# A latent cross-attention and expert kernel: head pairs multiplied out inside an unrolled item loop instead of ahead of it, and keys prepared batch by batch between items

## The chip, the core and the metric

The kernel runs on one core of a Trainium2 chip. The metric is device time in microseconds. Three timed runs of the kernel before gave 537.89 us as the median (537.79 to 538.76). An engine's instructions run in the order written; between engines the kernel waits on semaphores by hand. Engine names here are those of the profile: PE (TensorE), DVE (VectorE), ACT (ScalarE), POOL (GpSimd) and SP (SyncE, which here only starts DMAs).

## The reference, cut to what matters

Only the first block of the model is touched. `x` is 4 batches of 256 latents, `ctx` 4 batches of 512 tokens, each 128 wide; there are 16 heads of width 64.

```python
# block 0, attention (heads, dim_head = 16, 64; scale = dim_head ** -0.5)
x   = layer_norm(ctx, ln_m_g, ln_m_b)          # the tokens
lat = layer_norm(latents, ln_l_g, ln_l_b)      # the latents: a layer norm of the block's layer norm
q   = lat @ Wq
k, v = split(concat([x, lat], axis=1) @ Wkv)
attn = softmax(einsum('bhid,bhjd->bhij', q, k) * scale)
out  = einsum('bhij,bhjd->bhid', attn, v) -> (b, m, heads * dim_head)
return out @ Wout                              # added to the latents
# then: a top-2-of-8 expert layer, a second attention with a causal mask, a second expert layer, layer norms
```

## The kernel before

**Weights of a head are multiplied out.** For a head h the kernel needs A = Wq_h Wk_h^T and B = Wv_h Wout_h, both 128 x 128, so that scores are `lat A keys^T` and the output is `attn keys B`. Two heads are one pair p, and there are 8 pairs. `weights_T(p)` lets PE transpose the pair's three weight tiles into a PSUM bank and ACT copy them to `wqkvT`; `weights_AB(p)` makes the four products in float32. Each product is kept as two float16 numbers, high and low: ACT rounds it (`ab_all`, L483), DVE subtracts (L782). Every matrix of the attention is split in this way, and a product takes three float16 matmuls (high x high, high x low, low x high).

**Keys.** The 6 tiles of a batch (4 of tokens, 2 of latents) are normalised by DVE from `bn_stats`, with the inverse square root taken by POOL as a power (L320). For batches 1 to 3 POOL also applies the layer norm's gain and offset (L372, L377). The result `kvf` is needed in two forms: with tokens on the partitions (`kvh` by ACT L464, `kvl` by POOL L344), for `attn keys`; and transposed (`kth`, `ktl`: PE `keys_T`, ACT L470, DVE L792), for the scores.

**All of that is ahead of the items.** The 8 pairs, three batches of keys and the statistics of the fourth come before the first item in every engine's order; the fourth batch's transposes stand in item 0.

**Items.** An item n is a head and a batch: 64 in all, `n % 4` the batch, `n // 4` the head. For each of its two halves j of 128 queries: PE scores (L1247, 6 matmuls), DVE row maximum (L832), ACT exponential with the row sum (L494), ACT high part (L502), POOL low part (L340), and SP transposes both parts by a DMA (L276) into one of four slots of `ptT`. Three items later (`LAG = 3`) PE multiplies with the keys (`attend`, L1263 to L1265, 18 matmuls), ACT and DVE split the result (`yh`, `yl`), PE applies B (`project`, L1278 to L1280), and DVE adds to the latents (L850). The queries of item n+1 (L1222 to L1224, then ACT L474 and DVE L797) are made during item n. The order on each engine is written by hand; items 8 to 55 stand in a hardware loop of 8 items a turn, the first and the last 8 are written out. At the start of a head POOL copies its A and B from `ab_all` to `ab` (L329, L335).

**SP's queue.** SP starts the weights of the first two pairs, those of the other six when `x` has landed, eleven small loads, `w_in` (2 MB, one DMA) and then, in items 0 to 7, one 256 KB piece of `w_out` behind each item's transposes. In items 56 and 57 two such loads stand, in item 58 eight small ones (`b2d`).

## Time and profile before

| | us |
|---|---|
| median of three timed runs | 537.89 |
| the profiled execution: its own time | 537.83 |
| the profiled execution: span, first to last instruction | 535.8 |

| engine | busy in the span, us | share |
|---|---|---|
| PE | 485.8 | 91% |
| DVE | 400.1 | 75% |
| ACT | 374.1 | 70% |
| POOL | 271.5 | 51% |

The span starts with the preparation; the first scores of item 0 start at 42.61 us and those of item 3 at 58.79 us. From there to about 341 us the items run, and the rest is the expert layers and the second attention. "Granted clock" is the TensorE clock as a share of 2.4 GHz: 1.00 or 0.50 at any time, so a mean between them says how much of a stretch ran at each.

### The profile page before, as it was taken

Reading aid. Unit: us, or ns where it says so; the run is one execution under the profiler, and the core shown is the slowest. Engines: PE = TensorE matmul, PEld = TensorE weight load, DVE = VectorE, ACT = ScalarE, POOL = GpSimd, SP = SyncE. Lnnn points to the kernel's source line nnn. Section 1 sums busy time; section 2 is a strip of 40 time slices with the busy share of each in tenths; the row PEclk is TensorE's granted clock in tenths of the full one; section 3 lists DMA queues with packets and bytes.
Section 4 is the critical chain, followed back from the end, with each engine's and each line's share of the span. In section 5 each row is a group of like instructions: output and inputs, shape, how many; then the busy total and the mean of one; then the engine's idle time right before and its main releaser. Section 6 shows DMA issues by size and latency. Waiting matters only on the chain.

```text
span 535.8 us, 12552 instructions
## 1 busy us (share of the span) xinstructions
PE 485.8 (91%) x4149; PEld 372.3 (69%) x4149; DVE 400.1 (75%) x1063; ACT 374.1 (70%) x728; POOL 271.5 (51%) x232
## 2 busy tenths in 40 slices
PE   4456799999999999999999998899899699999993
PEld 4344577777777777777777776695568576777763
DVE  1995477777777777777777766467978779999998
ACT  2345898998989989989899987635644643455561
POOL 2576887777767777777777776512710200000002
PEclk9567999999999999999999999998999989999999
DMA  8450999999999999999999999900000201111001
GB/s 197 128 164 0 201 232 209 207 191 170 173 171 170 173 171 175 170 168 174 172 175 175 165 207 166 191 7 2 0 2 2 77 3 41 42 40 39 1 1 41
DMA packets 216355, 64.16 MB, mean 120 GB/s; under 512 B 201744, under 2 KB 212864, under 8 KB 216320
## 3 DMA queue, kind: packets, MB, share of 16 engines
q1 hardware_dynamic: 212064, 61.62, 59.6%
q10 hardware_dynamic: 4256, 2.10, 1.7%
q8 instruction: 19, 0.31, 0.2%
q14 instruction: 16, 0.13, 0.1%
HBM read 12.84 MB, written 0.52 MB: 25 GB/s over the span
## 4 chain that ended last, share of the span: by engine, by line
PE 71%; DVE 15%; DMA 4%; issue 3%; ACT 3%; POOL 2%; SPq 1%; ACTq 1%; DVEq 0%
PE ps L1247 20%; PE ps L1263 7%; PE ps L1265 7%; PE ps L1264 7%; PE ps L1172 3%; PE ps L1522 2%; PE ps L1524 2%; PE ps L1523 2%; PE ps L1507 2%; PE ps L1509 2%; PE ps L1508 2%; DMA ptT<-phl 2%; DMA ctx_sb<-in_ctx 2%; DVE early L771 1%; PE ps L1323 1%
## 5 line engine op out<-in xcount | busy, mean ns | idle before, releaser
L340 POOL TENSOR_TENSOR phl<-probs,phl 128x768 f16<-128x768 f32 x128 | 210.3, 1643 | 79.8 <-ACT phl L502 79.5
L832 DVE TENSOR_REDUCE neg_max<-ps 128x1 f32<-128x768 f32 x128 | 121.9, 953 | 38.3 <-PE ps L1247 37.6
L494 ACT ACTIVATE probs<-ps,neg_max 128x768 f32<-128x768 f32 x128 | 115.5, 903 | 18.7 <-DVE neg_max L832 16.6
L502 ACT CAST phl<-probs 128x768 f16<-128x768 f32 x128 | 106.5, 832 | 12.7 <-DMA ptT<-phl 7.2
L1247 PE MATMUL ps<-kv,qkh 128*128 128x512 f16 (+1 forms) x512 | 104.8, 327 | 6.4 <-ACT probs L494 6.4
L1263 PE MATMUL ps<-ptT,kv 128*128 128x256 f16 x384 | 104.7, 273 | 5.1 <-issue 3.5
L1265 PE MATMUL ps<-ptT,kv 128*128 128x256 f16 x384 | 104.7, 273 | 0.0
L1264 PE MATMUL ps<-ptT,kv 128*128 128x256 f16 x384 | 104.7, 273 | 0.0
L320 POOL TENSOR_TENSOR rstd<-var_e,minus_half 128x4 f32<-128x4 f32 (+2 forms) x13 | 14.2, 1089 | 160.6 <-DVE var_e L720 160.5
L1247 PEld LDWEIGHTS ps<-kv,qkh 128*128 128x128 f16 x512 | 47.3, 98 | 26.4 <-issue 4.3
L1247 PE MATMUL ps<-kv,qkl 128*128 128x512 f16 (+1 forms) x256 | 62.9, 327 | 0.0
L657 ACT ACTIVATE ptT<-ps,b1c 128x512 f32<-128x512 f32 x64 | 41.5, 686 | 26.2 <-PE ps L1509 19.2
L837 DVE TENSOR_TENSOR yl<-ps,yh 128x256 f16<-128x256 f32 x64 | 27.2, 424 | 43.6 <-ACT yh L506 43.6
L1263 PEld LDWEIGHTS ps<-ptT,kv 128*128 128x128 f16 x384 | 37.6, 98 | 16.9 <-issue 6.1
L850 DVE SCALAR_TENSOR_TENSOR x_cur<-ps,rden,x_cur 128x128 f32<-128x128 f32 x128 | 39.0, 346 | 11.8 <-DVE rden L843 10.2
L1522 PE MATMUL ps<-w2Th,ab_all 128*128 128x128 f16 x256 | 43.7, 219 | 1.4 <-DVE ptT L1088 1.4
L1524 PE MATMUL ps<-w2Th,ab_all 128*128 128x128 f16 x256 | 43.7, 219 | 0.0
L1523 PE MATMUL ps<-w2Tl,ab_all 128*128 128x128 f16 x256 | 43.7, 219 | 0.0
L1079 DVE TENSOR_TENSOR ab_all<-ptT,ab_all 128x512 f16<-128x512 f32 x64 | 41.1, 683 | 0.0
L1265 PEld LDWEIGHTS ps<-ptT,kv 128*128 128x128 f16 x384 | 37.6, 98 | 4.4
L1264 PEld LDWEIGHTS ps<-ptT,kv 128*128 128x128 f16 x384 | 37.6, 98 | 4.3
L1247 PEld LDWEIGHTS ps<-kv,qkl 128*128 128x128 f16 x256 | 25.2, 98 | 16.8 <-issue 0.3
(189 smaller groups left out, 963.1 us busy)
## 6 DMA issues: line engine op xcount, KB each, us to landing
ptT<-phl SPq DMA_TRANSPOSE x128, 3.8
w<-in_L_ffn_w_out SPq DMA_DIRECT2D x8, 256.0 KB, 3.5
w1n<-in_L_ffn_w SPq DMA_DIRECT2D x8, 256.0 KB, 2.9
w2n<-in_L_ffn_w SPq DMA_DIRECT2D x8, 256.0 KB, 3.1
ctx_sb<-in_ctx ACTq DMA_DIRECT2D x4, 256.0 KB, 9.4
w<-in_L_xattn_Wkv SPq DMA_DIRECT2D x1, 768.0 KB, 10.4
x_cur<-in_x ACTq DMA_DIRECT2D x1, 512.0 KB, 5.2
w<-in_L_xattn_Wq SPq DMA_DIRECT2D x1, 384.0 KB, 9.4
```

What stands on the lines that cost most here:

```text
L340: pool.tensor_tensor(lo, probs[:, j, :], hi, ALU.subtract).then_inc(probs_low_ready, 1)
L494: nc.scalar.activation(probs[:, j, :], S_PS[j][:, 0:NK], ACT.Exp, bias=neg_max[:, j:j + 1], accum_out=den[:, 2 * (k % 8) + j, :]).then_inc ...
L502: nc.scalar.copy(phl[:, k % 2, j, 0:NK], probs[:, j, :]).then_inc(probs_high_ready, 1)
L657: nc.scalar.activation(hf[:, f, :], bank(hidden_bank(g, f)), ACT.Gelu, bias=b1c[:, s, f:f + 1]).then_inc(gelu_ready, 1)
L832: nc.vector.tensor_reduce(neg_max[:, j:j + 1], S_PS[j][:, 0:NK], op=ALU.max, axis=AX.X, negate=True).then_inc(max_ready, 1)
L1247: last = mm(S_PS[j][:, lo:hi], w[:, k % 2, q], keys[:, b, lo:hi], start=start, stop=w is qkl, skip_group_check=True)
L1263: mm(y, kvh[:, b, i, :], ph, start=i == 0, stop=False, skip_group_check=True)
L1264: mm(y, kvh[:, b, i, :], pl, start=False, stop=False, skip_group_check=True)
L1265: last = mm(y, kvl[:, b, i, :], ph, start=False, stop=i == KT - 1, skip_group_check=True)
L1522: mm(o, hh[:, c, f, tok], w2Th[:, s, w], start=f == 0, stop=False)
L1523: mm(o, hh[:, c, f, tok], w2Tl[:, s, w], start=False, stop=False)
L1524: last = mm(o, hl[:, c, f, tok], w2Th[:, s, w], start=False, stop=f == FT - 1)
```

## The change

- The pairs are taken into the item loop. Pair 0 is made first; pair p's transposes stand in item 8(p-1)+1 and its products in item 8(p-1)+4 (for p = 1 in items 1 and 2). `ab` holds two pairs; `ab_all` and POOL's copies out of it are gone. The products share PSUM bank 7 with `project`.
- Keys of batch n+1 are transposed, and those of batch n+2 normalised, during item n. PE transposes the normalised tile; ACT applies gain and offset as it reads PSUM (now `ln_cols`, one number per partition) and casts the high part, DVE subtracts. The form with tokens on the partitions comes from one DMA transpose of `kth` and `ktl` together (`keys_back`). POOL has no part in this but the inverse square root. The latents' second norm is folded into one power: var * (1 + eps) + eps^2.
- In items 0 to 2 an item's second scores follow its first directly, and `queries_high(n+1)` stands behind `probs_high(n, 1)`, not ahead of item n's exponentials.
- The item loop is written out 64 times on every engine; no hardware loop is left in it.
- Loads: `x` is split in two; the contexts of batches 1 to 3 move from ACT's to SP's queue. The eleven small loads come after item 4's transposes, `w_in` in 8 pieces in items 5 to 12, `w_out` in items 13 to 20.

The core of the diff:

```diff
 # SP
-            sp.wait_ge(w_rest_loaded, 48)
-            ... small loads, w_in_sb in one load ...
+            pair_weights(0, 1, w_first_loaded)
+            load(sp, x_cur[:, QT:NT, :], ..., x_loaded[1])
+            for b in range(1, B):
+                load(sp, ctx_sb[:, b, :, :], ctx_v[:, b, :, :], ctx_loaded[b])
+            sp.wait_ge(ctx_loaded[1], 16)
+            pair_weights(1, NPAIR, w_rest_loaded)
+            def keys_back(b):
+                sp.wait_ge(keysT_high_ready, 2 * b + 2)
+                sp.wait_ge(keysT_low_ready, 2 * b + 2)
+                sp.dma_start_transpose(kv[:, 0, b, :, :]..., kv[:, 1, b, :, :]...).then_inc(kv_landed[b], 16)
...
+            keys_back(0)
             for n in range(ITEMS):
+                if n + 1 < B:
+                    keys_back(n + 1)
                 probs_T(n)
-                if n < E:
-                    load(sp, w_out_sb[:, n, :], A["L0_ffn_w_out"][n], w_out_loaded)
+                if n == B:
+                    small_loads()
+                if B < n <= B + E:
+                    load(sp, w_in_sb[:, n - B - 1, :, :], w_in_v[:, n - B - 1, :, :], w_in_loaded)
+                if B + E < n <= B + 2 * E:
+                    load(sp, w_out_sb[:, n - B - E - 1, :], A["L0_ffn_w_out"][n - B - E - 1], w_out_loaded)
 # ACT
+            def keys_T(b):
+                for k, (lo, hi) in enumerate(KEY_PARTS):
+                    act.wait_ge(keysT_made, 2 * b + k + 1)
+                    g = 2 - 2 * k
+                    nc.scalar.activation(early[:, b * NK + lo:b * NK + hi], KEYS_PS[k], ACT.Identity,
+                                         bias=ln_cols[:, g + 1:g + 2], scale=ln_cols[:, g:g + 1]).then_inc(keysT_copied, 1)
+                for k, (lo, hi) in enumerate(KEY_PARTS):
+                    act.wait_ge(keysT_copied, 2 * b + k + 1)
+                    nc.scalar.copy(kth[:, b, lo:hi], early[:, b * NK + lo:b * NK + hi]).then_inc(keysT_high_ready, 1)
...
+            for n in range(B - 1):
+                exponentials(n, 0)
+                keys_T(n + 1)
+                probs_high(n, 0)
+                exponentials(n, 1)
+                probs_high(n, 1)
+                if n in pairs_T:
+                    pair_T(pairs_T[n])
+                queries_high(n + 1)
+                if n in pairs_AB:
+                    pair_AB(pairs_AB[n])
 # DVE
+            for n in range(B - 1):
+                maximum(n, 0)
+                maximum(n, 1)
+                keys_low(n + 1)
+                if n + 2 < B:
+                    key_stats(n + 2)
+                queries_low(n + 1)
+                if n + 2 < B:
+                    normalise_keys(n + 2)
+                if n in pairs_AB:
+                    pair_AB_low(pairs_AB[n])
 # PE
-            with pe.Fori(1, ITEMS // 8 - 1) as p:
-                for k in range(8):
-                    item(p * 8 + k, k, p * 2)
...
+            for n in range(B - 1, ITEMS):
+                scores(n, 0)
+                if n in pairs_T:
+                    pair_T(pairs_T[n])
+                if n in pairs_AB:
+                    pair_AB(pairs_AB[n], 0)
+                if n + 1 < ITEMS:
+                    queries(n + 1)
+                if n in pairs_AB:
+                    pair_AB(pairs_AB[n], 1)
+                if n >= LAG:
+                    attend(n - LAG, 0)
+                scores(n, 1)
+                if n >= LAG:
+                    attend(n - LAG, 1)
+                if n > LAG:
+                    project(n - LAG - 1)
```

Three places in the engines' orders. First ACT, from its first work on PSUM to the first `qkh` (the queries of item 0). Before: copies of pair weights (L460), rounded products (L483), keys (L470, L464), of which the first rows are

```order
L460 COPY wqkvT<-ps 128x384 x2
L483 CAST ab_all<-ps 128x4x128
L460 COPY wqkvT<-ps 128x384
L483 CAST ab_all<-ps 128x4x128
L470 CAST kv<-ps 128x512
L470 CAST kv<-ps 128x256
L464 CAST kv<-early 128x768
```

and now all that precedes item 0's queries, then item 0's first exponential with batch 1's keys behind it:

```order
L416 COPY wqkvT<-ps 128x384
L421 CAST ab<-ps 128x4x128
L428 ACTIVATE early<-ps,ln_cols 128x256
L428 ACTIVATE early<-ps,ln_cols 128x512
L432 CAST kv<-early 128x256
L432 CAST kv<-early 128x512
L438 ACTIVATE qkh<-ps 128x256
L444 ACTIVATE probs,den<-ps,neg_max 128x768
L428 ACTIVATE early<-ps,ln_cols 128x256
L428 ACTIVATE early<-ps,ln_cols 128x512
L432 CAST kv<-early 128x256
L432 CAST kv<-early 128x512
```

Before, 23 rows stand between ACT's table load and its first `qkh`; now 6 do, and the four key operations of batches 1 to 3 stand inside items 0 to 2.

Second PE, in item 9, where the scores are followed by the transposes of pair 2 (L1103, ident,w), then by the queries of item 10 (L1157) and `attend` (L1191):

```order
L1173 MATMUL ps<-kv,qkl 128x512
L1173 MATMUL ps<-kv,qkl 128x256
L1103 MATMUL ps<-ident,w 128x128 x3
L1157 MATMUL ps<-kv,ab 128x256
L1158 MATMUL ps<-kv,ab 128x256
L1159 MATMUL ps<-kv,ab 128x256
L1191 MATMUL ps<-ptT,kv 128x256
```

Three transposes are new there; in item 12 the four products (L1134, L1135) stand around the queries in the same way.

Third SP. Before, behind the weight loads stood all small loads and `w_in`, and then the first transposes of probabilities (L276):

```order
L212 DMA qk1w<-in_L_xattn_k_w 128x128
L212 DMA qk1w<-in_L_xattn_gate_w 128x128
L212 DMA w_in_sb<-in_L_ffn_w_in 128x32x128
L276 DMA_TRANSPOSE ptT<-phl 128x12x128 x2
L212 DMA w<-in_L_ffn_w_out 128x512
```

and now the small loads stand between the transposes of item 4 and those of item 5:

```order
L290 DMA_TRANSPOSE ptT<-phl 128x12x128 x6
L214 DMA small<-in_L_ffn_w_gate 8x128
L214 DMA small<-in_L_ffn_router_w 8x128
L214 DMA b1n<-in_L_ffn_b 32x128
L214 DMA rows<-in_L_xattn_norm_w 128x128
L214 DMA rows<-in_L_xattn_gate_b 128x128
L214 DMA rows<-in_L_ffn_ln_w 128x128
L214 DMA rows<-in_L_ffn_ln_b 128x128
L214 DMA rb_row<-in_L_ffn_router_b 128x8
L214 DMA qk1w<-in_L_xattn_q_w 128x128
L214 DMA qk1w<-in_L_xattn_k_w 128x128
L214 DMA qk1w<-in_L_xattn_gate_w 128x128
```

Eleven loads moved from ahead of all transposes to the middle of them.

## Rows read from the trace of the kernel before

**Rows 1.** The chain of waits, shares by engine.
```profile
PE 71%; DVE 15%; DMA 4%; issue 3%; ACT 3%; POOL 2%; SPq 1%; ACTq 1%; DVEq 0%
```
**Rows 2.** Stages: us, length, busy of PE, PEld, DVE, ACT, POOL, PEclk, DMA share, GB/s.
```profile
13.50:40.70 27.20, 13.85 (x85) 10.69 (x86) 26.53 (x96) 10.76 (x21) 17.75 (x19) 0.63 0.49 142
...
157.60:194.20 36.60, 36.60 (x314) 28.52 (x312) 26.14 (x57) 33.28 (x64) 27.21 (x21) 1.00 0.93 172
...
304.00:340.60 36.60, 33.48 (x283) 25.51 (x282) 23.67 (x51) 29.47 (x56) 24.40 (x18) 1.00 1.06 187
```
**Rows 3.** Timeline, a steady item: start us, us, engine, line, operation [idle before].
```profile
173.47 0.81 PE L1247 MATMUL ps<-kv,qkh 128*128 128x512 f16 x4
174.95 0.95 DVE L832 TENSOR_REDUCE neg_max<-ps 128x1 f32<-128x768 f32 x1
175.37 0.38 ACT L474 ACTIVATE qkh<-ps 128x256 f16<-128x256 f32 x1
175.81 0.41 DVE L797 SCALAR_TENSOR_TENSOR qkl<-ps,qkh 128x256 f16<-128x256 f32 x1
176.01 0.90 ACT L494 ACTIVATE probs<-ps,neg_max 128x768 f32<-128x768 f32 x1 [0.26 <-DVE neg_max L832]
177.10 0.83 ACT L502 CAST phl<-probs 128x768 f16<-128x768 f32 x1
```
**Rows 4.** Timeline, the start, DVE and ACT.
```profile
6.00 0.49 DVE L712 BATCH_NORM_STATS2 stats<-x_cur 128x6 f32<-128x128 f32 x2 [6.00 <-DMA x_cur<-in_x]
7.36 0.87 DVE L712 BATCH_NORM_STATS2 stats<-ctx_sb 128x6 f32<-128x128 f32 x4 [0.87 <-DMA ctx_sb<-in_ctx]
8.26 0.51 DVE L718 BATCH_NORM_AGGREGATE mv<-stats 128x2 f32<-128x6 f32 x6
11.72 0.58 ACT L483 CAST ab_all<-ps 128x512 f16<-128x512 f32 x1 [0.45 <-PE ps L1203]
```
**Rows 5.** Timeline, keys and pairs being prepared, all engines.
```profile
20.50 0.48 ACT L460 COPY wqkvT<-ps 128x384 f32<-128x384 f32 x1 [8.20 <-PE ps L1172]
21.85 1.11 DVE L771 TENSOR_SCALAR early<-ctx_sb,mv,rstd 128x128 f32<-128x128 f32 x4
22.02 1.43 POOL L320 TENSOR_TENSOR rstd<-var_e,minus_half 128x6 f32<-128x6 f32 x1 [1.81 <-DVE var_e L720]
23.07 1.63 DVE L771 TENSOR_SCALAR early<-x_cur,mv,rstd 128x128 f32<-128x128 f32 x2
45.60 0.86 ACT L470 CAST kv<-ps 128x512 f16<-128x512 f32 x2 [2.28 <-PE ps L1172]
49.03 0.82 ACT L464 CAST kv<-early 128x768 f16<-128x768 f32 x1
```
**Rows 6.** Timeline of PE at the half clock, first scores and transposes.
```profile
42.61 1.46 PE L1247 MATMUL ps<-kv,qkh 128*128 128x512 f16 x4
43.86 0.85 PE L1247 MATMUL ps<-kv,qkl 128*128 128x512 f16 x2
44.50 1.40 PE L1172 MATMUL ps<-ident,early 128*128 128x128 f32 x6
```
**Rows 7.** Timeline of PE at the full clock, four float32 transposes and what follows.
```profile
345.07 0.60 PE L1172 MATMUL ps<-ident,w 128*128 128x128 f32 x4
345.51 0.22 PE L1278 MATMUL ps<-ab,yh 128*128 128x128 f16 x1
```
**Rows 8.** Timeline, item 3's first scores.
```profile
58.79 0.81 PE L1247 MATMUL ps<-kv,qkh 128*128 128x512 f16 x4 [1.01 <-ACT probs L494]
```
**Rows 9.** SP's queue: the first of eleven small loads, `w_in` behind them, and `b2d`.
```profile
19.53 0.34 SPq L212 DMA_DIRECT2D small<-in_L_ffn_w_gate  x1
24.79 0.78 SPq L212 DMA_DIRECT2D w_in_sb<-in_L_ffn_w_in  x1
323.98 3.13 SPq L212 DMA_DIRECT2D b2d<-in_L_ffn_b  x8
```
**Rows 10.** ACT's waits for DMA, 50 to 130 us: us, times, longest.
```profile
ACT phl L502 <- DMA ptT<-phl: 1.9, 3, 1.1
```

More of the change, by code:

```diff
@@ L14 @@
 NPAIR = HEADS // 2
-FIRST_PAIRS = 2
 WARM_UP = 28
@@ L522, in _ @@
-            for k in range(8):
-                item(k, k, first=True)
-            with act.Fori(1, ITEMS // 8 - 1) as p:
-                for k in range(8):
-                    item(p * 8 + k, k)
-            for k in range(8):
-                item(ITEMS - 8 + k, k, last=k == 7)
+                nc.scalar.copy(yh[:, n % 2, :], Y_PS[n % 2]).then_inc(attended_high_ready, 1)
+            pair_T(0)
+            pair_AB(0)
+            act.wait_ge(ln_loaded, 64)
+            keys_T(0)
+            queries_high(0)
@@ L795, in queries_low, with key_stats, latents, latents_variance @@
-            def queries_low(n, k):
+            def key_stats(b, split=False):
+                lat, tok = slice(b * KT + CT, (b + 1) * KT), slice(b * KT, b * KT + CT)
+                def latents():
+                    dve.wait_ge(x_loaded[min(b, 1)], 16)
+                    for j in range(QT):
+                        stats_of(x_cur[:, QT * b + j, :], b * KT + CT + j)
+                def latents_variance():
+                    return nc.vector.tensor_scalar(var_e[:, lat], mv[:, lat, 1], 1.0 + LN_EPS, LN_EPS * LN_EPS, ALU.mult, ALU.add)
+                def tokens():
+                    dve.wait_ge(ctx_loaded[b], 16)
+                    for i in range(CT):
+                        stats_of(ctx_sb[:, b, i, :], b * KT + i)
+                def aggregate(part):
+                    for i in range(part.start, part.stop):
+                        step(nc.vector.bn_aggr(mv[:, i, :], stats[:, i, :]))
+                latents()
+                if split:
+                    settle()
+                    aggregate(lat)
+                    settle()
+                    latents_variance().then_inc(key_var_ready, 1)
+                tokens()
+                settle()
+                aggregate(tok if split else slice(tok.start, lat.stop))
+                settle()
+                if not split:
+                    latents_variance().then_inc(key_var_ready, 1)
+                nc.vector.tensor_scalar(var_e[:, tok], mv[:, tok, 1], LN_EPS, None, ALU.add).then_inc(key_var_ready, 1)
@@ L1239, in scores @@
+            def scores(n, j):
+                b = n % B
                 if j == 0:
@@ L1281, in project @@
+                    last = mm(o, yl[:, n % 2, q], bw[:, 0, :], start=False, stop=True)
                 last.then_inc(projected_made, 1)
[L1283 to L1299 removed]
@@ L1301, in _ @@
-            pe.wait_ge(pair_wT_copied, NPAIR)
-            for k in range(8):
-                item(k, k, 0, first=True)
-            with pe.Fori(1, ITEMS // 8 - 1) as p:
-                for k in range(8):
-                    item(p * 8 + k, k, p * 2)
-            for k in range(8):
-                item(ITEMS - 8 + k, k, HEADS - 2, last=k == 7)
+            pair_T(0)
+            pair_AB(0, 0)
+            pair_AB(0, 1)
+            keys_T(0)
+            queries(0)
+            for n in range(B - 1):
+                scores(n, 0)
+                scores(n, 1)
+                keys_T(n + 1)
+                if n in pairs_T:
+                    pe.wait_ge(pair_ab_low_ready, 1)
+                    pair_T(pairs_T[n])
+                if n in pairs_AB:
+                    pair_AB(pairs_AB[n], 0)
+                queries(n + 1)
+                if n in pairs_AB:
+                    pair_AB(pairs_AB[n], 1)
@@ new lines, in _ @@
+            for n in range(B - 1, ITEMS):
+                scores(n, 0)
+                if n in pairs_T:
+                    pair_T(pairs_T[n])
+                if n in pairs_AB:
+                    pair_AB(pairs_AB[n], 0)
+                if n + 1 < ITEMS:
+                    queries(n + 1)
+                if n in pairs_AB:
+                    pair_AB(pairs_AB[n], 1)
+                if n >= LAG:
+                    attend(n - LAG, 0)
+                scores(n, 1)
+                if n >= LAG:
+                    attend(n - LAG, 1)
+                if n > LAG:
+                    project(n - LAG - 1)
```

537 lines of the change are left out of this document (195 added, 342 removed).

## The prediction

> **What bounds the kernel now.** I read the chain of waits first: PE holds 71% of it, DVE 15% [rows 1]. The stages say where each has its part. While the items run PE is busy all the time: 36.60 of 36.60 us for eight items, so an item takes 36.6 / 8 = 4.575 us [rows 2]. ACT is close behind with 33.28 us. In one steady item ACT waits once, 0.26 us for the row maximum [rows 3]. Whatever is added to PE there is paid in full; what is added to ACT is hidden only as far as PE is lengthened with it. Ahead of the items no engine is full but DVE, 26.53 of 27.20 us, and PE stands at a mean granted clock of 0.63 [rows 2]. Item 0's first scores start at 42.61 us [rows 6] and item 3's at 58.79 [rows 8], after which PE runs on. So the change trades preparation under DVE's bound for work between items, and I settle two things: when item 3 now starts, and what is added to the PE-bound stretch behind it. Nothing behind item 63 changes in kind.
>
> **When item 0 starts.** DVE could begin when 512 KB of `x` had landed at 6.00, and the tokens of batch 0 were there at 7.36 [rows 4]. Now 128 KB of `x` and a quarter of the context lead, with half the weights beside them: I estimate 4 and 5.5 us from those two rows. Tokens' statistics 0.87, four of the six aggregations in 0.51 (0.35), the variance about 0.2 [rows 4], POOL's root below 1.43 [rows 5]: 8.2 us. In DVE's order the low parts of pair 0 come next. PE's 28 warm-up transposes end at about 6.4 in the timeline; three transposes 0.45, the copy 0.48 [rows 5], four products 0.7, the rounding 0.58 [rows 4], the subtraction 0.7, with hand-overs of 0.1: 9.6. Six normalisations 1.11 + 0.6 [rows 5]: 11.3. Four transposes at the half clock, 1.40 / 6 = 0.23 each [rows 6]: 12.2. ACT's Identity of 512 columns, by 0.86 for 512 and 256 [rows 5], 0.55; the cast of 256, by 0.82 for 768, 0.35: 13.1. DVE meanwhile makes batch 1's statistics (0.49 + 0.87 + 0.51 + two variances = 2.3, to 13.65) and only then the low latents, 0.35: 14.0. Queries 0.9 at the half clock, `qkh` 0.38, `qkl` 0.41 [rows 3] with hand-overs: item 0 starts at about 16.0 us, 26.6 before its old time. Bounds 14.5 (loads as early as their order allows) and 18.5 (contexts 1 to 3, now on SP, share the engines with batch 0).
>
> **How long items 0 to 2 take.** Before, PE could start item n+1 while ACT was in item n's second half: three items took 58.79 - 42.61 = 16.2 us. Now `queries_high(n+1)` is last on ACT, so an item is a closed chain. Scores to maximum: 174.95 - 173.47 = 1.48 us [rows 3]; at the half clock the six matmuls take 44.71 - 42.61 = 2.10 [rows 6], so 2.44. Maximum 0.95, hand-over 0.11. Then ACT: exponential to next 177.10 - 176.01 = 1.09, keys 0.86 + 0.95 and gaps = 1.95, high part 0.88, second exponential 1.09, high part 0.88, `qkh` 0.38 [rows 3, 5]. Then 0.1, `qkl` 0.41, 0.1. Sum 9.4 us at the full clock. At the half clock 0.96 more ahead and about 0.65 in which ACT waits for the late transposes: 11.05. Item 1 has pair 1's copy besides, 0.48 [rows 5]; pair 1's rounding lies behind item 2's `qkh` and costs nothing. Three items: 28.7 to 33.6 us. DVE's other work in them (statistics 2.3, low keys 0.9) lies beside ACT's 6.3. Its 1.7 us of normalisation stands ahead of the next maximum, 0.15 us more than the 1.48 it has; and it can be slowed: two tiles took 1.63 us where four had taken 1.11 [rows 5]. I add 0.3 and, for that, up to 2. Value 32.0, from the half clock's side, since PE works only some 6 us of 11 there. The stretch with such gaps had 0.63 [rows 2].
>
> Item 3 starts at 16.0 + 32.0 = 48.0 where it started at 58.79: **-10.8 us**. Bounds: 14.5 + 29.0 = 43.5 (-15.3), and 18.5 + 33.9 + 2 = 54.4 (-4.4).
>
> The clock above was read from the granted clock of [rows 2]. The Trainium skill says in "TensorE: Matmul & The Clock Gate", "What's actually happening", that the throttled state is the default and that activity releases it, which speaks against spreading PE's work thin. By that rule alone, all three items at the half clock, the sum below would be 33.9 - 32.0 = 1.9 us more; by full-clock rows alone 3.0 less.
> Of the slow normalisation the Trainium skill, "SBUF — State Buffer", "SBUF: two separate sides", says that VectorE and GpSimd share a port pair as an exclusive lock and that the loser waits for the whole instruction. The trace agrees so far: two tiles 1.63 us. By that rule each of two normalisations could stand behind one of POOL's subtractions, about +1 us on the sum.
>
> **What is added behind item 3.** Six pairs, three transposes and four products each. Four float32 transposes of 128 columns take 345.51 - 345.07 = 0.44 us [rows 7], 0.11 each; seven 0.77, and 0.1 for two switches: 0.87. Six times: **+5.2 us**. ACT gets 0.48 + 0.58 a pair against 8 x 0.26 = 2.1 us of waiting in eight items and the PE time just added, so it hides. `project` waits for the copy or the low parts out of bank 7, about 2 us later than these are ready. Bounds: 4.6 (six times 0.77) and, if ACT's 1.06 came in series each time, 11.0.
>
> SP: the eleven small loads took 24.79 - 19.53 = 5.3 us of its queue [rows 9] and now stand ahead of item 5's transposes. ACT's `probs_high(7)` is behind the landing of those. Read across the timeline of a steady item, SP is idle about 1 us between transposes and ACT needs a landing some 2.8 us after it, so 5.3 - 1.0 - 2.8 = 1.5 reaches ACT and at most that PE: **+1.5 us**. The eight 256 KB loads that stood one to an item before gave ACT 1.9 us of waits [rows 10] with PE full after; `w_in` in eight such pieces I cost at nothing more. Bounds: 0, and dearly: `b2d` held SP for 3.13 us [rows 9] and PE lost 36.60 - 33.48 = 3.1 us in that stretch [rows 2], a price of one for one, so 5.3 and, for `w_in`'s pieces at 0.6 us each, 4.8: 10.1.
>
> The PE-bound stretch may open at the half clock, until activity lifts it. Before, PE's scores ran at it from 42.61 for about 3 us [rows 6], half of which is lost time: 0 to 2 us, **+1.0**.
>
> The written-out loop I cost at nothing: at its turns PE had no gap, 36.60 of 36.60 [rows 2]. POOL loses work, but in [rows 2] it is busy 27.21 of 36.60 and bounds nothing.
>
> Sum: -10.8 + 5.2 + 1.5 + 1.0 = -3.1 us. The profiled execution took 537.83 us for a span of 535.8, and stands 0.06 under the median. So 534.7 us.
>
> **The rivals.**
> *SP's queue decides (slower).* Loads put among the transposes delay them by as much as they occupy SP. Price 10.1 instead of 1.5: -10.8 + 5.2 + 10.1 + 1.0 = +5.5, 543.3 us. It decides as soon as the queue costs over 4.6. For it: `b2d`'s one for one. Against it: `b2d` came behind two items with two large loads each, and single loads were absorbed.
> *The first items stay short (much faster).* Full clock, early loads: -15.3 + 5.2 + 1.5 = -8.6, 529.2 us. For it: most of this chain is ACT and DVE, whose durations are known. Against it: PE's sparse work, and DVE's fixed order.
> *Preparation only changes place (no change).* The start comes at 18.5 and the items take 33: item 3 at 51.5, -7.3 + 5.2 + 1.5 + 1.0 = +0.4, 538.2 us. For it: DVE and ACT have the same tiles to do, now behind one another.
> That loads come no earlier, so that item 0's start hardly moves, is the far end of the last one; 1.2 MB less ahead of batch 0 speaks against it.
>
> **How the numbers follow.** 0.2% is about 1.1 us, what a measurement can tell here. Forecast 0.48 (532 to 537.5), the short items 0.22, only moved 0.14, SP's queue 0.16. Faster: all of the short items, 0.44 of the forecast, 0.04 of the moved: 0.70. Same: 0.04 and 0.08, 0.12. Slower: 0.02 and 0.16, 0.18. The range goes from 529.2 to halfway into the queue's price: 529 to 540.5.
>
> **What would show it.** Item 0's first scores at 14.5 to 18.5 us. Item 3's first scores at 45 to 51, with three nearly equal items of 9.5 to 11.5 us in which ACT's row is keys, high, exponential, high, queries without a gap. Six places with 0.8 to 0.9 us more PE time, and eight-item stretches of 37.5 us. In items 7 to 9 an ACT wait for the DMA of `ptT` of 1 to 2 us. The forecast is wrong if item 3 starts after 52, if PE has gaps behind the pair's places, or if that DMA wait is over 4 us.

## The result and the profile after

The changed kernel takes 551.1 us as the median of four runs (549.98 to 554.04), the kernel before 538.05 beside it (537.79 to 538.76): a ratio of 1.0249 [1.0206, 1.0292]. It is 13 us slower, where 3 us less was forecast, and it lies outside the range of 529 to 540.5.

Two lines of the page of the changed kernel: the busy times, and the granted clock in 40 slices.

```profile
PE 496.3 (90%) x4149; PEld 373.3 (68%) x4149; DVE 401.3 (73%) x1045; ACT 378.1 (69%) x732; POOL 243.3 (44%) x181
PEclk8766998999999999999999999998999999999999
```

The span grew by 12.7 us (548.5 against 535.8). The chain of waits does not tell why: its shares, with PE at 59%, add up to only 82% of the span, since it was followed back no further than about 100 us, so they can't be set against [rows 1]. The stretch from item 3's start to item 63's tells more. Here it is before and then in the changed kernel (stretch, us, busy us of PE, PEld, DVE, ACT and POOL with their instruction counts, granted clock, DMA share, GB/s):

```profile
58.79:336.30 277.51, 274.63 (x2334) 213.34 (x2335) 195.31 (x414) 248.40 (x479) 204.35 (x150) 1.00 0.99 181
51.14:350.40 299.26, 290.20 (x2400) 221.44 (x2401) 203.26 (x420) 255.46 (x489) 194.59 (x119) 0.99 0.89 177
```

PE is busy for 15.6 us more and idle for 9.1 us instead of 2.9: it got more work than was forecast, and it was made to wait. The timeline of the changed kernel's PE gives the starts of items 0 to 3 (start, us, engine, line, operation, idle before); the scores are line 1173 now.

```profile
17.30 1.44 PE L1173 MATMUL ps<-kv,qkh 128*128 128x512 f16 x4 [0.98 <-DVE qkl L743]
26.66 1.00 PE L1173 MATMUL ps<-kv,qkh 128*128 128x512 f16 x4 [2.83 <-DVE qkl L743]
39.28 1.44 PE L1173 MATMUL ps<-kv,qkh 128*128 128x512 f16 x4 [2.89 <-DVE qkl L743]
51.14 1.23 PE L1173 MATMUL ps<-kv,qkh 128*128 128x512 f16 x3 [1.36 <-ACT qkh L438]
```

Item 0 starts at 17.30, 25.3 us sooner than in [rows 6]; item 3 at 51.14, 7.65 sooner than in [rows 8]. From there I followed the start of every item. An item is again 4.575 us, except these (in us over that pitch):

| place | what is there | extra |
|---|---|---|
| item 3 | PE still at the half clock | 1.3 |
| items 8, 9, 12 | small loads' delay; pair 2's transposes and products | 1.4 + 4.5 + 2.15 = 8.0 |
| items 17, 25, 33, 41, 49 | transposes of pairs 3 to 7 | 5 x 1.0 |
| items 20, 28, 36, 44, 52 | products of pairs 3 to 7 | 5 x 2.0 |
| item 62 | `b2d` | 0.4 (before: 2.6) |

So 24.7 us are added behind item 3, 3.0 of the old stalls are gone, and from item 63's start to the end it is 198.1 us instead of 199.5 (198.1 to 199.9 over the versions below, so this may be scatter): -7.65 + 24.7 - 3.0 - 1.4 = +12.7.

Where a pair's 3.0 us go stands in the same timeline of PE, with one row of DVE (the accumulation of the item before):

```profile
164.97 0.61 DVE L769 SCALAR_TENSOR_TENSOR x_cur<-ps,rden,x_cur 128x128 f32<-128x128 f32 x2
165.73 0.52 PE L1103 MATMUL ps<-ident,w 128*128 128x128 f32 x3 [0.47 <-DVE x_cur L769]
...
179.49 0.49 PE L1173 MATMUL ps<-kv,qkl 128*128 128x512 f16 x2
180.45 0.46 PE L1134 MATMUL ps<-wqkvT 64*128 64x128 f32 x2 [0.47 <-DVE x_cur L769]
180.75 0.38 PE L1135 MATMUL ps<-w,wqkvT 64*128 64x128 f32 x2
181.06 0.28 PE L1157 MATMUL ps<-kv,ab 128*128 128x256 f16 x1
...
181.49 0.49 PE L1134 MATMUL ps<-wqkvT 64*128 64x128 f32 x2
181.82 0.38 PE L1135 MATMUL ps<-w,wqkvT 64*128 64x128 f32 x2
182.13 0.28 PE L1191 MATMUL ps<-ptT,kv 128*128 128x256 f16 x1
```

Both places stand right behind the item's first scores and write PSUM bank 7, which DVE is still reading: PE stops until L769 is through. The two matmuls of the scores' last row would let the next one begin 0.32 us behind the row's start, at 179.81, so 0.64 us are lost before the products begin. And each of the four products is two matmul records: two products take 0.61 us (180.45 to 181.06), the other two 0.64 (181.49 to 182.13) and 0.10 ahead of them, 2.0 us with the wait. At the transposes it is 0.64 + 0.35 = 1.0.

The waits of PE between 60 and 345 us in the changed kernel (us in total, times, longest) hold nothing else of size:

```profile
PE ps L1103 <- DVE x_cur L769: 4.6, 6, 2.3
PE ps L1134 <- DVE x_cur L769: 3.0, 6, 0.6
PE ps L1191 <- issue: 1.2, 1, 1.2
```

The longest, 2.3, is at item 9, and the 1.2 is in item 8. The timeline of SP, ACT and PE there:

```profile
66.75 0.52 SPq L214 DMA_DIRECT2D small<-in_L_ffn_w_gate  x1
71.31 0.43 SPq L214 DMA_DIRECT2D qk1w<-in_L_xattn_gate_w  x1
71.84 4.07 SPq L290 DMA_TRANSPOSE ptT<-phl  x2
75.96 0.58 SPq L214 DMA_DIRECT2D w_in_sb<-in_L_ffn_w_in  x1
...
76.65 0.83 ACT L452 CAST phl<-probs 128x768 f16<-128x768 f32 x1 [2.56 <-DMA ptT<-phl]
78.01 0.27 PE L1191 MATMUL ps<-ptT,kv 128*128 128x256 f16 x1 [1.24 <-issue]
82.20 0.83 ACT L452 CAST phl<-probs 128x768 f16<-128x768 f32 x1 [1.32 <-DMA ptT<-phl]
84.68 0.52 PE L1103 MATMUL ps<-ident,w 128*128 128x128 f32 x3 [2.26 <-DVE x_cur L769]
```

The small loads hold SP from 66.75 to 71.74, and ACT then waits twice for a transpose. In item 8 PE waits itself: its `attend` needs item 5's second transpose, which was issued at 74.42 and landed at 77.92. In item 9 the lateness comes to PE through DVE's accumulation. There PE stands from 82.25 to 84.68, and just behind that it runs at the half clock (two of item 9's `attend` matmuls, 0.21 us apart instead of 0.11, and the stretch at the half clock, columns as above):

```profile
85.53 0.42 PE L1191 MATMUL ps<-ptT,kv 128*128 128x256 f16 x1
85.74 0.42 PE L1192 MATMUL ps<-ptT,kv 128*128 128x256 f16 x1
85.18:88.59 3.41, 3.41 (x17) 2.12 (x15) 0.65 (x2) 2.58 (x5) 2.21 (x2) 0.50 1.13 236
```

PE is busy for all of these 3.41 us at a granted clock of 0.50 and so gets through half as much, which costs 1.7 us. The loads' share of the 8.0 us, 8.0 - 3.15 (pair 2 at the price of run 1, 1.0 + 2.15) = 4.9, is therefore not one delay handed on: about 3.2 us are waits of PE (1.4 in item 8, 1.8 in item 9 beyond a pair's usual 0.64), and 1.7 us are the half clock.

Last, items 1 and 2, which took 12.62 and 11.86 us where item 0 took 9.36. Timeline of all engines in item 1:

```profile
26.12 1.32 POOL L341 TENSOR_TENSOR rstd<-var_e,minus_half 128x6 f32<-128x6 f32 x1 [10.10 <-DVE var_e L713]
27.41 3.23 POOL L346 TENSOR_TENSOR phl<-probs,phl 128x768 f16<-128x768 f32 x2
27.48 3.25 DVE L725 TENSOR_SCALAR early<-x_cur,mv,rstd 128x128 f32<-128x128 f32 x2 [0.92 <-POOL rstd L341]
30.65 1.10 DVE L725 TENSOR_SCALAR early<-ctx_sb,mv,rstd 128x128 f32<-128x128 f32 x4
31.67 1.81 DVE L750 TENSOR_REDUCE neg_max<-ps 128x1 f32<-128x768 f32 x2
32.65 0.90 ACT L444 ACTIVATE probs<-ps,neg_max 128x768 f32<-128x768 f32 x1 [6.55 <-DVE neg_max L750]
```

DVE's two tiles of latents last exactly as long as POOL's two subtractions beside them, 1.66 us a tile against 1.64 us a subtraction. The row maximum stands behind them on DVE, and ACT waits 6.55 us for it.

### The profile page after: what moved, and what is told of

It is laid out like the page before. It is cut to its first block, busy times and chain, and to the rows that moved or that the text cites. A ratio compares the mean times of both kernels' runs of the same rounds, so it can differ in the third digit from the quotient of the medians.

```text
span 548.5 us, 11779 instructions
## 1 busy us (share of the span) xinstructions
PE 496.3 (90%) x4149; PEld 373.3 (68%) x4149; DVE 401.3 (73%) x1045; ACT 378.1 (69%) x732; POOL 243.3 (44%) x181
## 4 chain that ended last, share of the span: by engine, by line
PE 59%; DVE 11%; ACT 5%; issue 3%; POOL 2%; DMA 2%; DVEq 0%; ACTq 0%; POOLq 0%
PE ps L1173 15%; PE ps L1191 6%; PE ps L1193 6%; PE ps L1192 6%; PE ps L1103 3%; ACT probs L444 3%; PE ps L1462 2%; PE ps L1463 2%; PE ps L1464 2%; PE ps L1447 2%; PE ps L1449 2%; PE ps L1448 2%; DMA ptT<-phl 2%; PE ps L1263 1%; DVE mid L1010 1%
## 5 line engine op out<-in xcount | busy, mean ns | idle before, releaser
L1173 PE MATMUL ps<-kv,qkh 128*128 128x512 f16 (+1 forms) x512 | 108.7, 337 | 8.1 <-DVE qkl L743 6.7
L1191 PE MATMUL ps<-ptT,kv 128*128 128x256 f16 x384 | 105.5, 275 | 2.6 <-issue 1.4
L1173 PEld LDWEIGHTS ps<-kv,qkh 128*128 128x128 f16 x512 | 48.5, 100 | 30.1 <-ACT qkh L438 9.5
L1173 PE MATMUL ps<-kv,qkl 128*128 128x512 f16 (+1 forms) x256 | 64.7, 335 | 0.0
L1191 PEld LDWEIGHTS ps<-ptT,kv 128*128 128x128 f16 x384 | 37.8, 98 | 15.1 <-issue 3.3
L1462 PE MATMUL ps<-w2Th,mid 128*128 128x128 f16 x256 | 43.7, 219 | 2.6 <-DVE ptT L1019 1.4
L1464 PE MATMUL ps<-w2Th,mid 128*128 128x128 f16 x256 | 43.7, 219 | 0.0
L769 DVE SCALAR_TENSOR_TENSOR x_cur<-ps,rden,x_cur 128x128 f32<-128x128 f32 x128 | 39.1, 347 | 6.3 <-issue 0.4
L1463 PE MATMUL ps<-w2Tl,mid 128*128 128x128 f16 x256 | 43.7, 219 | 0.0
L456 ACT CAST yh<-ps 128x256 f16<-128x256 f32 x64 | 23.8, 371 | 26.5 <-PE ps L1193 26.4
L1010 DVE TENSOR_TENSOR mid<-ptT,mid 128x512 f16<-128x512 f32 x64 | 41.2, 686 | 0.0
```

Source lines behind the costliest of these rows:

```text
L1010: nc.vector.tensor_tensor(hl[:, c, f, :], hf[:, f, :], hh[:, c, f, :], ALU.subtract).then_inc(units_low_ready, 1)
L1173: last = mm(S_PS[j][:, lo:hi], w[:, n % 2, q], keys[:, b, lo:hi], start=start, stop=w is qkl, skip_group_check=True)
L1191: mm(y, kvh[:, b, i, :], ph, start=i == 0, stop=False, skip_group_check=True)
L1462: mm(o, hh[:, c, f, tok], w2Th[:, s, w], start=f == 0, stop=False)
L1463: mm(o, hh[:, c, f, tok], w2Tl[:, s, w], start=False, stop=False)
L1464: last = mm(o, hl[:, c, f, tok], w2Th[:, s, w], start=False, stop=f == FT - 1)
```

## The experiments

The theory after this reading: four causes, each local. (a) The loads among the transposes delay SP and reach PE one for one. (b) A pair's PE work costs 1.6 us, not 0.87, and (c) its place adds a wait on bank 7. (d) In items 1 and 2 DVE's normalisation is held by POOL's subtractions. The rival to (a) is that pair 2's wait makes the delay, to (b) and (c) that pairs are cheap and something else stands at their items, to (d) that the chain statistics, root, normalisation, transposes sets the pitch anyway. All times are medians; the kernel before took 537.85, 538.29 and 538.59 in the three groups of runs (1 to 4, 5 to 8, 9 and 10).

**1. The small loads ahead of the items.**

```diff
+            small_loads()
             keys_back(0)
...
-                if n == B:
-                    small_loads()
```

> The changed kernel with the eleven small loads put ahead of all transposes again (SP is idle there from 11.1 to 16.3 us); everything else as changed. Theory (SP's queue): the 5.1 us they took behind item 4 delayed item 5's transposes, ACT waited 2.56 and 1.32 us for their landing, and that is what lengthened item 8 by 1.4 and item 9 by 3.5 us beyond the other items with transposes of a pair. Without them item 8 takes 4.58 and item 9 5.6 us, and the whole is about 5 us faster than the changed kernel (546). Rival (the pieces of w_in and DMA traffic do it, not the small loads): items 8 and 9 stay within 1 us of what they are, 550 us.

545.81 us, 1.0148 [1.0123, 1.0173] of before, 5.3 below the changed kernel. Item 8 is back at 4.58, item 9 at 5.57 like every transposing item, ACT no longer waits for a DMA between 60 and 110 us, and the clock stays at 1.00 there. The pieces of `w_in` are still there, so alone they cost nothing. PE's wait at pair 2 falls to that of the others:

```profile
81.08 0.52 PE L1102 MATMUL ps<-ident,w 128*128 128x128 f32 x3 [0.47 <-DVE x_cur L768]
```

**2. A pair's PE work behind the first `attend`.** The same work in another place in the item; ACT's copy goes behind the exponential.

```diff
 # PE, item n
+                if n + 1 < ITEMS:
+                    queries(n + 1)
+                if n >= LAG:
+                    attend(n - LAG, 0)
                 ... pair_T / pair_AB ...
-                if n + 1 < ITEMS:
-                    queries(n + 1)
-                if n >= LAG:
-                    attend(n - LAG, 0)
```

> The changed kernel with the pair's transposes and products moved behind the first half of attend on PE (both products together), and ACT's copies of them behind the item's first exponential. Theory (the bank): PE's extra 1.0 us in an item with transposes is 0.64 of waiting until DVE has read bank 7 plus 0.35 of work; that of an item with products, 2.0 us, is the same wait plus 1.25 of work plus 0.1. Both waits vanish, 6 x 1.28 = 7.7 us less than the changed kernel (543.4), with items of 4.93 and 5.9 to 6.0 us. Rival (ACT is the bound, its 1.06 us a pair push the exponentials, and PE's wait only shows it): less than 2 us gained, PE waits appear at the scores instead.

543.15 us, 1.0097 [1.0068, 1.0125], 8.0 below the changed kernel. Item 28's timeline on PE now:

```profile
176.33 0.27 PE L1193 MATMUL ps<-ptT,kv 128*128 128x256 f16 x1
176.54 0.48 PE L1134 MATMUL ps<-wqkvT 64*128 64x128 f32 x2
...
177.30 0.48 PE L1134 MATMUL ps<-wqkvT 64*128 64x128 f32 x2
177.63 0.38 PE L1135 MATMUL ps<-w,wqkvT 64*128 64x128 f32 x2
177.94 0.82 PE L1173 MATMUL ps<-kv,qkh 128*128 128x512 f16 x4
```

From 176.44 to 177.94 the four products take 1.5 us, and no wait on bank 7 is left between 60 and 345 us. A pair costs 0.33 + 1.51 = 1.84 us; the other 1.2 was the place, 7.1 us for six pairs. (c) holds; the size in (b) was 0.2 us too small. The median's 8.0 contains something else too: items 8 and 9 are 5.99 and 6.13 us instead of 5.98 and 9.03, and PE does not fall to the half clock there, so 2.2 us of the loads' delay went with the move.

**3. The first items reordered, first try.** DVE normalises behind both maxima, ACT's keys move behind the second exponential, POOL's root goes between its two subtractions.

```diff
 # DVE, items 0 to 2
-            normalise_keys(1)
...
                 maximum(n, 1)
-                keys_low(n + 1)
+                normalise_keys(n + 1)
                 ... key_stats(n + 2) ...
+                keys_low(n + 1)
...
-                if n + 2 < B:
-                    normalise_keys(n + 2)
 # POOL
+                probs_low(n, 0)
                 keys_rstd(n + 2, 0, KT, 2 * n + 6)
-                for j in range(QT):
-                    probs_low(n, j)
+                probs_low(n, 1)
 # ACT: keys_T(n + 1) moves behind exponentials(n, 1)
```

> The changed kernel with another order in items 0 to 2: DVE normalises the next batch's keys behind the item's two maxima instead of ahead of them, ACT transposes' copies stand behind the second exponential, POOL takes the inverse root between its two subtractions. Theory (the shared port): the normalisation of two tiles took 3.25 us in items 1 and 2, starting and ending with two subtractions of POOL (3.23 us), and this held the maximum back; in the new place nothing of POOL's runs beside it, two tiles take 0.6, items 1 and 2 take 9.5 to 10.5 instead of 12.6 and 11.9 us, item 3 starts at 45 to 47 instead of 51.1, and the whole is 5 us less than the changed kernel (546). Rival (the closed chain and the half clock make the items long): item 3 at 50 or later.

554.84 us, 1.0309 [1.0287, 1.0332]: 3.7 above the changed kernel, a miss. Items 0 to 3 start at 17.35, 29.48, 41.91 and 54.46. The normalisation met a subtraction again in its new place, and it now had the transposes behind it with nothing to cover them:

```profile
22.39 1.64 POOL L346 TENSOR_TENSOR phl<-probs,phl 128x768 f16<-128x768 f32 x1 [6.32 <-ACT phl L452]
22.44 2.44 DVE L725 TENSOR_SCALAR early<-ctx_sb,mv,rstd 128x128 f32<-128x128 f32 x4
```

Four tiles take 2.44 us, where four take 1.10 in the changed kernel. The difference of 1.34 is one subtraction's 1.64 less the 0.3 that a tile takes alone. It is half of what was lost: item 0 took 12.13 us instead of 9.36, and the other half was not taken apart.

**4. The three edits together.**

> The three edits together on the changed kernel: small loads first, pairs behind attend, first items in the new order. If the three causes are separate and additive, 5 + 7.7 + 5 us less than the changed kernel: about 533, some 4 to 5 us under the kernel before. If two of them share one cause (ACT late for either reason), the gains overlap and it stays at 538 or above.

541.97 us, 1.0075 [1.0055, 1.0095]. From 551.1: -5.3, -8.0 and +3.7 add up to 541.5. The medians look additive, but this is chance. In the traces runs 1 and 2 shorten items 8 and 9 by 4.9 and 2.9 us, and the two edits together by 5.5, so 2.2 us are counted twice; what hides it is the stretch from item 63 on, which is shortest in the changed kernel (198.1 us; 198.7 to 199.9 in runs 1 to 4).

**5. GpSimd's subtractions of items 0 and 1 cut short**, from 768 columns to 4, to have the normalisation alone at the port. The low parts of these probabilities are left out; POOL sets them to zero once at the start.

```diff
+                if n < 2:
+                    lo, hi = lo[:, 0:4], hi[:, 0:4]
+                    pool.tensor_tensor(lo, probs[:, j, 0:4], hi, ALU.subtract).then_inc(probs_low_ready, 1)
```

> The changed kernel, with GpSimd's two subtractions of probabilities in items 0 and 1 cut to 4 columns of 1024 (the low parts of those probabilities are zero, so this part of the computation is left out). If the normalisation of items 1 and 2 is long (3.25 us for two tiles) because GpSimd's long subtraction holds the memory port beside it: the two-tile rows of L725 fall to about 0.6 us in both items, the maxima come about 2.6 us earlier, the periods of items 1 and 2 fall from 12.6 and 11.9 to about 9.5, item 3 starts at about 46 instead of 51, and the whole is about 546 (-5). If the first items are bound by the chain statistics, root, normalisation, transposes alone, the rows get short but item 3 stays within 1.5 us of 51, and the whole at 550 to 551. If the rows stay at 3 us, the port is not the cause.

547.43 us, 1.0146 [1.0105, 1.0187], 3.7 below the changed kernel. Timeline of item 1:

```profile
27.36 0.36 POOL L349 TENSOR_TENSOR phl<-probs,phl 128x4 f16<-128x4 f32 x2
27.43 0.62 DVE L732 TENSOR_SCALAR early<-x_cur,mv,rstd 128x128 f32<-128x128 f32 x2 [0.93 <-POOL rstd L342]
27.96 1.10 DVE L732 TENSOR_SCALAR early<-ctx_sb,mv,rstd 128x128 f32<-128x128 f32 x4
28.99 0.95 DVE L757 TENSOR_REDUCE neg_max<-ps 128x1 f32<-128x768 f32 x1
```

The two tiles take 0.62 instead of 3.25 us, the periods of items 1 and 2 fall to 10.00 and 9.79, item 3 starts at 46.39. (d) holds: items 0 to 2 take 29.15 us instead of 33.84, so 4.7 of the 5.3 us that the tiles were held reach item 3, and 0.65 of them are given back in item 3, which runs longer at the half clock (6.50 instead of 5.85).

**6. No preparation of pairs 1 to 7.** All heads use pair 0's matrices, so that part of the computation is left out.

```diff
-        pairs_T = {pair_T_item(p): p for p in range(1, NPAIR)}
-        pairs_AB = {pair_AB_item(p): p for p in range(1, NPAIR)}
+        pairs_T, pairs_AB = {}, {}
```

> The changed kernel without the preparation of head pairs 1 to 7 (all heads use the matrices of pair 0, so this part of the computation is left out). By the trace of the changed kernel each of pairs 3 to 7 costs 3.0 us (1.0 at its transposing item, 2.0 at its multiplying item), pair 1 and 2 more because the loads' delay of the transposes comes in through the pair's wait: expected 18 to 21 us less than the changed kernel, about 531, and items 3 to 60 at the pitch of 4.58. By the prediction's price (0.87 a pair, six pairs) it would be 5 to 6 less, about 545. If item 9 stays long by 3 us or more without pairs, the small loads alone stop PE.

532.53 us, 0.9897 [0.9855, 0.9938], 18.6 below the changed kernel: 3.1 for each of the six pairs behind item 3. But items 8 and 9 still take 7.50 and 5.65 us, 4.0 over the pitch. The loads' delay is there without any pair. It is not one for one: one small load took 2.04 us in this execution, so that the eleven held SP for 6.7 us (65.95 to 72.68) and ACT waited 4.03 and 0.77 us for transposes, while PE lost these 4.0 us and another 0.4 in items 13 and 16, and stayed at the full clock.

**7. The kernel before with only the new order of loads.**

```diff
+                if n == B:
+                    small_loads()
+                if B < n <= B + E:
+                    load(sp, w_in_sb[:, n - B - 1, :, :], w_in_v[:, n - B - 1, :, :], w_in_loaded)
+                if B + E < n <= B + 2 * E:
+                    load(sp, w_out_sb[:, n - B - E - 1, :], A["L0_ffn_w_out"][n - B - E - 1], w_out_loaded)
```

> The kernel before with nothing but the changed kernel's order of loads on SyncE's queue: the eleven small loads behind item 4's transposes, w_in in pieces at items 5 to 12, w_out at 13 to 20. If the loads' 5.0 us on the queue make ScalarE wait for a transpose (2.6 and 1.3 us in the changed kernel) and TensorE has no second wait there to pass it on, about +2 us (540). If the ring of buffers swallows it, within 0.5 of 537.9. If the delay reaches TensorE in full as in the changed kernel, +5 (543).

543.77 us, 1.0100 [1.0066, 1.0133]: +5.5, the dear end of the expectation. The middle value of the expectation, +2, was my prediction's reasoning once more, and it failed once more. Item 8 takes 9.62 us (+5.04), item 13 6.14 (+1.57). The timeline of SP, ACT and PE:

```profile
72.50 0.97 SPq L212 DMA_DIRECT2D small<-in_L_ffn_w_gate  x1
78.04 4.83 SPq L277 DMA_TRANSPOSE ptT<-phl  x2
83.54 0.83 ACT L507 CAST phl<-probs 128x768 f16<-128x768 f32 x1 [3.93 <-DMA ptT<-phl]
85.47 0.28 PE L1268 MATMUL ps<-ptT,kv 128*128 128x256 f16 x1 [3.20 <-DMA ptT<-phl]
```

5.4 us of queue, 3.93 of waiting in ACT, 3.20 in one gap of PE. Behind this gap PE runs at the half clock from 86.73 to 90.14, as in item 9 of the changed kernel, so that 3.4 of item 8's 5.04 us are waiting and 1.7 the clock. In item 13 PE waits for a transpose that was issued at 105.89 and landed at 111.51, while SP is still 2.4 us behind POOL and starts a piece of `w_in` in each item: here, with a delay ahead of them, the pieces do not let it shrink. So (a) holds in that the loads alone cost about 5 us; that it is one for one does not: the queue was held for 5.0, 6.7 and 5.4 us (changed kernel, 6, 7), PE's waits were 3.2, 4.4 and 4.9, and the half clock added 1.7 in the first and the last.

**8. Both moves, and the first items in a third order.** DVE takes item n's first maximum, then normalises batch n+1, then takes the second maximum; POOL does both subtractions and then the root; ACT makes the next queries ahead of the second cast of probabilities.

```diff
 # DVE, items 0 to 2
+                if n:
+                    normalise_keys(n + 1)
                 maximum(n, 1)
...
-                    normalise_keys(n + 2)
 # POOL: keys_rstd(n + 2) moves behind both probs_low(n, j)
 # ACT:  queries_high(n + 1) moves ahead of probs_high(n, 1)
```

> The small loads ahead of the items, a pair's TensorE work behind the first attend, and the first items in another order: VectorE takes the first maximum of item n ahead of normalising the keys of n+1 and the second behind it, ScalarE casts the next queries ahead of the second cast of probabilities, GpSimd does both subtractions ahead of the next inverse root. If the first items wait on order alone: item 3 starts at about 47 (51.1 in the changed kernel), and the whole at 533.5, below the kernel before. If GpSimd's subtractions still meet the normalisation at the port, or the keys' chain of statistics, root, normalisation and transposes sets the pitch, item 3 stays at 50 to 52 and the whole at 537 to 539; as in the earlier reordering it could be 54, and 541.

535.33 us (533.45 to 536.67, six runs), 0.9937 [0.9911, 0.9962]: below the kernel before. Item 3 starts at 46.51.

**9. The same without the first items' new order**, and **10. the version of 8 again**, run side by side.

> The small loads ahead of the items and a pair's TensorE work behind the first attend, with the changed kernel's order of the first three items. If the gains of single edits add up (5.3 for the loads, 8.0 for the places): 537.8, not to be told from the kernel before, and item 3 at about 50 to 51. If they overlap (item 9 was repaired by both: 9.03 to 5.57 by the one and to 6.13 by the other), 539 to 540.

> The version with all three edits once more, beside the one without the reordered first items. If the first items' order is worth what item 3's start says (46.5 against about 51): 3 to 5 us below that one, and 535.3 as in the first run, 0.5% under the kernel before. If the start's gain is given back by TensorE's half clock at item 3 (7.1 instead of 5.9 there), 2 to 3.

Run 9: 539.61 us, 1.0020 [1.0003, 1.0036]; item 3 at 51.12. This is the overlap that its expectation had as the second case, 539 to 540, and not the sum of 537.8; item 9 takes 4.91 us. Run 10: 535.34 us, 0.9929 [0.9906, 0.9952]; item 3 at 45.60. The first items' order is worth 4.3 us, and what 8 showed stands: 0.7% below the kernel before. In the timeline of run 10 POOL is through with item 0's second subtraction and the root when DVE normalises the next keys in item 1:

```profile
26.06 1.64 POOL L345 TENSOR_TENSOR phl<-probs,phl 128x768 f16<-128x768 f32 x1 [0.25 <-ACT phl L451]
27.66 1.32 POOL L340 TENSOR_TENSOR rstd<-var_e,minus_half 128x6 f32<-128x6 f32 x1
29.02 0.60 DVE L724 TENSOR_SCALAR early<-x_cur,mv,rstd 128x128 f32<-128x128 f32 x2 [0.22 <-POOL rstd L340]
```

Its ledger against the span of before: item 3 -13.2, item 3's half clock +2.4, six pairs 6 x 1.84 = +11.0, old stalls -3.0, item 62 +0.2, the rest +0.1: -2.5, measured -2.3 (533.5 against 535.8).

## Why the prediction was wrong, step by step

| step | predicted | measured | shown by |
|---|---|---|---|
| item 0 starts | 16.0 (14.5 to 18.5) | 17.30 | trace; 16.2 to 17.65 over the versions |
| items 0 to 2 | 32.0 | 33.84 | trace; 29.2 with the port free (5) |
| item 3 against before | -10.8 | -7.65 | sum of the two |
| six pairs | +5.2 | +18.1 | trace; 6 gives 18.6; by 2 the place is 7.1 of it and the work 11.0 |
| small loads | +1.5 | +4.9: waits 3.2, half clock in item 9 1.7 | trace (8.0 less pair 2's 3.15); 1 gives 5.3, 6 gives 4.0, 7 gives 5.5 |
| `w_in` in pieces | 0 | 0, with no delay ahead of them | 1 |
| half clock at item 3 | +1.0 | +1.3 | trace |
| unrolled loop | 0 | 0 | pitch 4.575 before and after |
| old stalls, item 63 to the end | 0 | -3.0 and -1.4 | traces only |

**The pairs were the step that failed most, by 13 us.** Two errors lie in it, 5.8 us of size and 7.1 of place. First, seven operations were priced as seven transposes, 0.11 each, from [rows 7]: 0.87 a pair, where the work alone is 1.84. The transposes were right; the four products take 1.5 us. For item 0 the prediction had priced four products by the rows of before, 0.7, but not here. In the timeline of before, with what follows on PE:

```profile
30.32 0.50 PE L1202 MATMUL ps<-wqkvT 64*128 64x128 f32 x4 [2.08 <-DVE ab_all L782]
30.61 0.43 PE L1203 MATMUL ps<-w,wqkvT 64*128 64x128 f32 x4
30.97 0.55 PE L1172 MATMUL ps<-ident,w 128*128 128x128 f32 x3
```

Four products are eight records, and they are over in 0.65 us. Even this price would have fallen short: 3 x 0.11 + 0.65 = 1.0 a pair, +5.9 for six. In the changed kernel the same eight records take twice as long, for pair 0 too (8.28 to 9.6 us). The two kernels differ in one thing there. Before, the products of the pair's two heads, which lie in partitions 0 to 63 and 64 to 127, stand together, and the trace has their records in couples 0.01 to 0.04 us apart. Now the second head's products wait on a semaphore (`pair_ab_made`) for the first head's, and the records come one by one, 0.11 us or more apart. That this wait is what doubles the price is read from the two traces; no run took it out.

Second, of waits I looked only at the one that `project` would have, and found it covered. The bank has another user: the accumulation of the item before, on DVE, reads it until about 0.6 us after the first scores have been issued. PE has nothing behind the waiting instruction that it may take instead, so the 0.64 us at each of twelve places are paid; moving the work away gave back 0.67 at a pair's transposes and 0.50 at its products. That my upper bound was 11.0 did not help, since it put the doubt on ACT, where nothing happened: `ACT wqkvT` and `ACT ab` wait for PE, 0.2 and 0.3 us.

**The small loads were the second, by 3.4 us.** The 5.3 us that they hold the queue [rows 9] were 5.0 in the changed kernel. The two slacks subtracted from it, 1.0 of SP and 2.8 of ACT, had no row: they were read off a steady item, in which SP's row merges issuing and waiting. After the loads, SP started transposes at 71.84, 76.64, 80.67, 85.69 and 90.07: 4.56 us an item, with a piece of `w_in` in each, against a pitch of 4.575. At each of these POOL's part had been ready for 0.4 to 4.5 us, so SP was the late one. A queue that is as slow as the bound engine makes up for nothing, so the delay stays until the others have lost as much. The waits, 3.2 us for a forecast 1.5, are one half of the miss. The other half had no term at all: behind its gap of 2.3 us PE ran at the half clock in item 9, which cost 1.7 us, and behind item 3 the prediction has no half clock. The clock fell behind the stall in 7 too (a gap of 3.2 us), but not in 6 (2.8 and 0.9) nor in 2 (1.3 and 0.7), so what decides it is open. The rival that read one for one from `b2d` [rows 9, 2], with a chance of 0.16, came near in its size for the small loads, 5.3 for 4.9 to 5.5, but partly by luck: the waits alone are less, and 1.7 us of clock fill up the sum. It was wrong for the `w_in` pieces, which cost nothing once no delay is ahead of them.

**Items 0 to 2** came out close in the sum, 33.84 for 32.0, for partly wrong reasons. The closed chain was right for item 0 (9.36 against 9.4 at the full clock), though PE ran at the half clock for the first 3 us of it. I had allowed 0.3, and up to 2, for the slowed normalisation; it was held 2.65 us in each of items 1 and 2, and experiment 5 gives 4.75 back. The rule of the Trainium skill that the prediction names ("SBUF — State Buffer", "SBUF: two separate sides": the loser of the shared port waits for the whole instruction) agrees with the trace for the subtractions: 1.66 us beside 1.64. By it I had reckoned about 1 us on the sum, one held instruction a normalisation; each of the two tiles was held, by a subtraction of its own. For POOL's root the trace does not bear it out: in [rows 5] four tiles took 1.11 us, no longer than alone, with the root's 1.43 us beside them. The prediction's sum with all three items at the half clock, 33.9, seems to hit the 33.84, but 4.7 us of these are the port: with the port free the three items took 29.15, next to the full-clock end of 28.7, although the mean granted clock of this stretch was 0.73 there (0.70 in the changed kernel). Most of the chain is DVE's and ACT's, as the rival of the short items had said.

**The start, and the clock at item 3,** were right to 1.3 us. The step "nothing behind item 63 changes" and the old stalls at the end were wrong in my disfavour by 4.4 us. The 1.4 behind item 63 may be scatter. Of `b2d`'s stall it is known that it stays with the new loads alone (7: item 62 loses 2.1 us) and falls to 0 to 0.6 in every version of the changed kernel, without pairs too (6: 0.2). The eight loads held SP no shorter (3.8 us against 3.1), but SP came to them less late: item 59's first transpose was issued 5.2 us behind POOL's part of it before, and 4.2 in the changed kernel. Why SP is less late was not tried and stays open.

From the forecast's -3.1 it is +3.15 (item 3), +12.9 (pairs), +3.4 (loads), +0.65 (clock and item 62) and -4.4 (old stalls and the end), which makes +12.6 of the 12.7. The mechanism of the gain was right, that of the costs was undersized. The version of runs 8 and 10 shows how much of it was the change as such: with the loads ahead, the pairs behind `attend` and the normalisation clear of POOL, it comes out 3 us faster than before, near the number that was forecast for the change as it stood. That is chance: its terms are -13.2 for a forecast -10.8 at item 3, +11.0 for +5.2 in the pairs, +2.4 for +1.0 in the clock, nothing for +1.5 in the loads, and -3.0 of old stalls for nothing.

## What to carry to other kernels

Price an operation from its own rows, record count included, and ask whether it will stand there as it stood: the same eight records took 0.65 us side by side and 1.5 with a wait between their halves. For work put into an engine that is always full, ask for every user of the PSUM bank it writes, at the very place in the order; moving the same instructions 1.5 us later was worth 1.2 us a pair. A DMA queue whose transposes come at the pace of the bound engine has no slack for loads, although four slots stand behind it: put loads ahead of such a stretch. A wait of the bound engine can cost more than its length, when the clock falls behind it.

## What the runs showed of the hardware

- A DVE `TENSOR_SCALAR` of one 128x128 float32 tile takes 0.34 us alone (0.26 from start to start in a row of them) and 1.66 us beside a POOL subtraction of 1.64 us that had started 0.07 us sooner; two such in a row were each held by one subtraction. POOL's inverse root of 128x6, 1.43 us long, did not lengthen four of these tiles (1.11 us). A row maximum out of PSUM (0.95 us) was not lengthened in any of these traces (at most 0.96).
- A float32 product of 64x128 by 64x128 is two matmul records. Four products occupy PE for 1.25 to 1.5 us at the full clock where the two heads' products follow one another with a wait between them, and for 0.65 us in the kernel before, where the records of partitions 0 to 63 and 64 to 127 come in couples.
- Eleven small loads hold SP's queue for 5.0 to 5.4 us, 0.28 to 0.54 each, except for single ones of 0.97 (run 7) and 2.04 (run 6, 6.7 us in all).
- Behind a gap of PE of 2.3 us in item 9 of the changed kernel and one of 3.2 us in run 7, the granted clock was 0.50 for 3.4 us with PE busy throughout, 1.7 us lost; behind a gap of 2.8 us in run 6 it stayed at 1.00.
- Item 3, which opens the stretch in which PE is full, took 5.85 to 7.09 us over the versions of the changed kernel instead of 4.58; in run 10 its first scores still ran at the half clock (1.44 us). The three versions with the shortest items 0 to 2 (28.3, 29.2 and 30.3 us) had 7.0, 6.5 and 7.1, but one with 34.7 us had 6.7, so what sets it is open.
